# Audio tower kernel: attention sums normalised in their own layout with transferred reciprocals, and one product for both diagonal blocks

### What does this kernel compute?

```python
attn = einsum('bhqd,bhkd->bhqk', q, k) / sqrt(16)          # 8 heads of 16
bias = where(pos <= 0, pos * log(0.9), 0)                  # pos = key - query
attn = softmax(attn + bias, axis=-1)
out  = einsum('bhqk,bhkd->bqhd', attn, v).reshape(batch, seq_len, 128)
h    = h + einsum('bsh,oh->bso', out, w_out) + b_out
```

### Which lines change?

The two halves of the heads stay where TensorE leaves them, in a buffer that is now double. SyncE gathers the sums of weights from the partitions 16, 48, 80 and 112 into 80 rows of 25; VectorE takes their reciprocals; SyncE writes these to DRAM and reads them back, each spread over the 32 partitions of its head. GpSimd multiplies the weighted sums with them. w_out is laid out for this on the host, with zeros between the heads, and the projection takes two products for each 125 tokens instead of one. The projection of a row comes one iteration later, and all that follows it too. The two turns, VectorE's division and ScalarE's copy of the turned sums are gone. Second, the two products that add the diagonal blocks of a head's transposed scores become one, over both blocks. In the diff, signatures and unchanged pieces are left out.

```diff
@@ run_pipeline
-    for i in range(-3, B + 2):
+    for i in range(-3, B + 3):
@@ buffers
-        w_out = sb("w_out", [D, D])
+        w_out = sb("w_out", [D, 2, D])
...
-        o_sb = sb("o_sb", [D, 2, T])
-        o_rec = sb("o_rec", [D, NT, NH])
-        o_n = sb("o_n", [D, NT, NH, HD])
-        ot = sb("ot", [D, T])
+        o_sb = sb("o_sb", [D, 2, 2, T])
+        o_den, o_rec = sb("o_den", [NH * NC, CHUNK]), sb("o_rec", [NH * NC, CHUNK])
+        o_wide = sb("o_wide", [D, 2, T])
+        ot = sb("ot", [D, 2, T])
@@ SyncE
+            def weight_sums(row):
+                sp.wait_ge(s_oev, row.count(2))
+                if row.after(1):
+                    sp.wait_ge(s_rec, row.plus(-1).count())
+                sp.dma_start(o_den[:], o_sb[HD:D:CG, row.u % 2, :, :].rearrange(
+                    "p g (c t) -> p (g c) t", t=CHUNK)).then_inc(s_den, 16)
+
+            def recip_out(row):
+                sp.wait_ge(s_rec, row.count())
+                sp.dma_start(recips[row.u % 2].rearrange("(n t) -> n t", t=CHUNK), o_rec[:]).then_inc(s_rd, 16)
+
+            def recip_rows(row):
+                sp.wait_ge(s_rd, row.count(16))
+                if row.after(1):
+                    sp.wait_ge(s_on, row.plus(-1).count())
+                sp.dma_start(o_wide[:].rearrange("p g t -> p (g t)"),
+                             recips[row.u % 2].rearrange("(j o n) -> j o n", j=HG, o=1).broadcast_to(
+                                 [HG, CG, 2 * T])).then_inc(s_wide, 16)
...
             def iteration(i):
-                here, new, nxt, done = (i.plus(k) for k in (5, 3, 1, -2))
+                here, new, nxt, old, last = (i.plus(k) for k in (5, 3, 1, -1, -2))
+                if last.exists:
+                    recip_rows(last)
                 if new.exists:
                     stack(new)
+                if old.exists:
+                    weight_sums(old)
                 if nxt.exists:
                     max_rows(nxt)
+                if old.exists:
+                    recip_out(old)
+                if last.exists:
+                    spill(last)
                 if begins_group(here) and here.group > 0:
                     normed_rows(here.group)
-                if done.exists:
-                    spill(done)
@@ GpSimd
+            def o_normed(row):
+                pool.wait_ge(s_wide, row.count(16))
+                if row.after(1):
+                    pool.wait_ge(s_prj, row.plus(-1).count())
+                pool.tensor_tensor(ot[:], o_sb[:, row.u % 2, :, :], o_wide[:], ALU.mult).then_inc(s_on, 1)
...
-                scan, ahead, here, done = (i.plus(k) for k in (7, 6, 5, -2))
-                if begins_group(here) and here.group > 0:
-                    normed_low(here.group)
-                    parts_of_x(here.group)
+                scan, ahead, here, last, done = (i.plus(k) for k in (7, 6, 5, -2, -3))
                 if begins_group(scan) and scan.group > 0:
                     differences(scan.group)
                 if done.exists:
                     deviation(done)
+                if last.exists:
+                    o_normed(last)
                 if begins_group(ahead) and ahead.group > 0:
                     deviation_of_inputs(ahead.group)
+                if begins_group(here) and here.group > 0:
+                    normed_low(here.group)
+                    parts_of_x(here.group)
@@ ScalarE
-                act.copy(h_all[0:P, row.u, :], ps_tail[0:P, 0:NT * D]).then_inc(s_h2, 1)
+                act.copy(h_all[0:P, row.u, :], ps_tail[0:P, NT * D:2 * NT * D]).then_inc(s_h2, 1)
...
-                if row.after(1):
-                    act.wait_ge(s_oq, row.plus(-1).count())
-                act.copy(o_sb[:, g, :], ps_o[:, 0:T]).then_inc(s_oev, 1)
-
-            def o_turned_out(row):
-                act.wait_ge(s_ot, row.count())
-                if row.after(1):
-                    act.wait_ge(s_prj, row.plus(-1).count())
-                act.copy(ot[:], ps_tail[:, 0:T]).then_inc(s_otb, 1)
+                if row.after(2):
+                    act.wait_ge(s_on, row.plus(-2).count())
+                act.copy(o_sb[:, row.u % 2, g, :], ps_o[:, 0:T]).then_inc(s_oev, 1)
...
+                    if h == 6 and last.exists:
+                        h2_out(last)
-                    if h == 5 and old.exists:
-                        o_turned_out(old)
-                    if h == 7 and old.exists:
-                        h2_out(old)
@@ VectorE
-            def o_normed(row):
-                dve.wait_ge(s_oq, row.count())
-                o = ps_tail[0:P, :].rearrange("p (t h d) -> p t h d", t=NT, h=NH)
-                dve.reciprocal(o_rec[0:P, :, :], o[:, :, :, HD]).then_inc(s_rec, 1)
-                dve.wait_ge(s_rec, row.count())
-                rec = o_rec[0:P, :, :].rearrange("p t (h o) -> p t h o", o=1).broadcast_to([P, NT, NH, HD])
-                dve.tensor_tensor(o_n[0:P, :, :, :], o[:, :, :, 0:HD], rec, ALU.mult).then_inc(s_on, 1)
+            def recip(row):
+                dve.wait_ge(s_den, row.count(16))
+                if row.after(1):
+                    dve.wait_ge(s_wide, row.plus(-1).count(16))
+                dve.reciprocal(o_rec[:], o_den[:]).then_inc(s_rec, 1)
...
-                    if h == 0 and done.exists:
-                        dve.wait_ge(s_h2, done.count())
-                        stats(done, lambda t: h_all[0:P, done.u, t * D:(t + 1) * D], st2, s_st2)
-                    if h == 1 and done.exists:
+                    if h == 0 and done.exists:
                         dve.wait_ge(s_st2, done.count(NT))
                         aggregate(done, st2, mv2, ve2, s_ag2, s_ve2)
-                    if h == 4 and old.exists:
-                        o_normed(old)
+                    if h == 7 and last.exists:
+                        dve.wait_ge(s_h2, last.count())
+                        stats(last, lambda t: h_all[0:P, last.u, t * D:(t + 1) * D], st2, s_st2)
+                    if h == 5 and old.exists:
+                        recip(old)
@@ TensorE
                 for t in range(NT):
-                    dst = ps_st[h % 2][0:P, t * T:(t + 1) * T]
-                    pe.matmul(dst, head(1, row, h, ROWS_ALL, t * P, P), head(0, row, h, ROWS_ALL, 0, T),
-                              start=True, stop=True)
-                    last = pe.matmul(dst[:, t * P:(t + 1) * P], identb[0:P, 0:P], diag[0:P, t, :],
-                                     start=False, stop=True, skip_group_check=True)
-                last.then_inc(s_st, 1)
+                    pe.matmul(ps_st[h % 2][0:P, t * T:(t + 1) * T], head(1, row, h, ROWS_ALL, t * P, P),
+                              head(0, row, h, ROWS_ALL, 0, T), start=(t == 0), stop=(t == NT - 1),
+                              skip_group_check=True)
+
+                blocks = ps_st[h % 2][0:P, 0:(NT + 2) * P].rearrange("p (a t) -> p a t", t=P)[:, 0:NT + 2:NT + 1, :]
+                pe.matmul(blocks, identb[0:P, 0:P], diag[0:P, :, :],
+                          start=False, stop=True, skip_group_check=True).then_inc(s_st, 1)
...
-            def turn_to_tokens(row):
-                if row.plus(4).exists:
-                    pe.wait_ge(s_vsb, row.plus(4).count())
-                else:
-                    pe.wait_ge(s_h2, row.plus(-1).count())
-                pe.wait_ge(s_oev, row.count(2))
-                for t in range(NT):
-                    for g in range(2):
-                        last = pe.transpose(ps_tail[0:P, (2 * t + g) * D:(2 * t + g + 1) * D],
-                                            o_sb[:, g, t * P:(t + 1) * P], identf[:])
-                last.then_inc(s_oq, 1)
-
-            def turn_o(row):
-                pe.wait_ge(s_on, row.count())
-                turn(ps_tail, lambda t: o_n[0:P, t, :, :].rearrange("p h d -> p (h d)")).then_inc(s_ot, 1)
-
             def project(row):
-                pe.wait_ge(s_otb, row.count())
+                pe.wait_ge(s_on, row.count())
+                if row.after(1):
+                    pe.wait_ge(s_h2, row.plus(-1).count())
...
-                    dst = ps_tail[0:P, t * D:(t + 1) * D]
-                    pe.matmul(dst, ot[:, t * P:(t + 1) * P], w_out[:], start=True, stop=False)
+                    dst = ps_tail[0:P, (NT + t) * D:(NT + t + 1) * D]
+                    for g in range(2):
+                        pe.matmul(dst, ot[:, g, t * P:(t + 1) * P], w_out[:, g, :], start=(g == 0), stop=False)
...
-                    if h == 4 and old.exists:
-                        turn_to_tokens(old)
+                    if h == 5 and last.exists:
+                        project(last)
-                    if h == 5 and old.exists:
-                        turn_o(old)
-                    if h == 7 and old.exists:
-                        project(old)
```

More of the change, by code:

```diff
@@ L38 @@
 H_RING = 4
+CHUNK = 25
+NC = T // CHUNK
 PIECE = 2 * D
@@ L149, in begins_group, with attention_phase @@
     return row.exists and row.u % U == 0
```

(59 more changed lines are left out.)

### What does the profiler show before the change?

The page is one execution under the profiler, slowest core; times in us unless marked ns, Lnnn a source line. Parts: engine busy times, 40 slices in busy tenths (PEclk is TensorE's granted clock), DMA queues, the critical chain, the costliest instruction groups (busy, mean ns, idle before and its releaser), DMA issues. The chain is left out here.

```text
span 1062.2 us, 29481 instructions
## 1 busy us (share of the span) xinstructions
PE 1002.8 (94%) x10088; PEld 821.1 (77%) x10088; DVE 867.6 (82%) x1979; ACT 750.1 (71%) x1839; POOL 188.4 (18%) x324
## 2 busy tenths in 40 slices
PE   3799999999999999999999999689999999999997
PEld 2577777777777777777777777368888888888886
DVE  6788888888888888888888886268888888888886
ACT  2277777777777777777777877357777777777775
POOL 4232232232231241241242121100000000000000
PEclk8599999999999999999999999779999999999999
DMA  2312322322322322322322221101111111111111
GB/s 51 95 50 78 89 57 75 89 60 73 91 59 75 90 60 73 89 62 73 86 63 75 79 68 32 36 5 48 48 50 48 46 47 49 50 48 46 47 50 40
DMA packets 115000, 65.03 MB, mean 61 GB/s; under 512 B 74632, under 2 KB 113808, under 8 KB 114860
## 3 DMA queue, kind: packets, MB, share of 16 engines
q1 hardware_dynamic: 114140, 62.94, 21.9%
q10 hardware_dynamic: 720, 0.20, 0.1%
HBM read 15.36 MB, written 16.38 MB: 30 GB/s over the span
## 5 line engine op out<-in xcount | busy, mean ns | idle before, releaser
L745 DVE TENSOR_REDUCE mx<-ps_s 125x2 f32<-125x500 f32 x512 | 333.1, 672 | 85.4 <-PE ps_s L911 83.4
L571 ACT ACTIVATE pt<-ps_st 125x500 f32<-125x500 f32 x512 | 296.7, 596 | 91.7 <-PE ps_st L938 89.7
L1146 ACT ACTIVATE hid<-ps_h,b_sel 128x250 f32<-128x250 f32 x512 | 198.1, 470 | 60.8 <-PE ps_h L1286 60.4
L936 PE MATMUL ps_st<-stacks 100*125 100x250 bf16 x1024 | 233.5, 280 | 1.0 <-ACT pt L571 0.3
L911 PE MATMUL ps_s<-stacks 96*125 96x250 bf16 x1024 | 201.0, 279 | 11.8 <-DVE mx L745 10.2
L938 PE MATMUL ps_st<-bf_consts 125*125 125x125 bf16 x1024 | 198.6, 220 | 0.0
L1286 PE MATMUL ps_h<-xt_all,ws 128*128 128x250 bf16 x1536 | 186.8, 271 | 0.0
L1296 PE MATMUL ps_e<-hid_h,ws 128*128 128x250 bf16 x1024 | 185.2, 270 | 0.2 <-DVE hid_l L1219 0.2
L936 PEld LDWEIGHTS ps_st<-stacks 100*125 100x125 bf16 x1024 | 140.2, 137 | 29.3 <-ACT pt L571 21.3
L1286 PEld LDWEIGHTS ps_h<-xt_all,ws 128*128 x1536 | 149.8, 98 | 16.0 <-issue 0.2
L1219 DVE TENSOR_TENSOR hid_l<-hid,hid_h 128x1000 bf16<-128x1000 f32 x128 | 153.7, 1201 | 4.5
(11 more groups left out here) (176 smaller groups left out, 1363.5 us busy)
## 6 DMA issues: line engine op xcount, KB each, us to landing
stacks<-parts SPq DMA_DIRECT2D x384, 62.5 KB, 2.6
h_rows<-h_all SPq DMA_DIRECT2D x64, 125.0 KB
h_ring<-h_rows SPq DMA_DIRECT2D x64, 125.0 KB
out_h<-out_sb SPq DMA_DIRECT2D x64, 125.0 KB
wf<-in_w SPq DMA_DIRECT2D x16, 256.0 KB, 3.4
xq_rows<-xq SPq DMA_DIRECT2D x48, 62.5 KB
xe_rows<-xe SPq DMA_DIRECT2D x48, 62.5 KB, 2.4
x_raw<-in_x SPq DMA_DIRECT2D x16, 125.0 KB, 3.6
```

The costliest lines, as they stand in the source:

```text
L571: act.activation(pt[0:P, h, :, :].rearrange("p a t -> p (a t)"), ps_st[h % 2][0:P, 0:NT * T], ACT.Exp, scale=LAMBDA).then_inc(s_exp, 1)
L745: dve.tensor_reduce(mx[0:P, h * NT:(h + 1) * NT], ps_s[h % 2][0:P, 0:NT * T].rearrange("p (a t) -> p a t", a=NT), AX_X, ALU.max).then_inc( ...
L936: pe.matmul(dst, head(1, row, h, ROWS_ALL, t * P, P), head(0, row, h, ROWS_ALL, 0, T), start=True, stop=True)
L1146: last = act.activation(hid[:, k, c, :], ps_h[2 * k + half][:, j * T:(j + 1) * T], ACT.Gelu, bias=b1_sel[:, c, k, b:b + 1])
```

### What were the times without the change?

| | |
|---|---|
| median of 3 runs | 1064.22 us (1063.13 to 1064.5) |
| the profiled execution | 1064.38 us, span 1062.2 us |
| PE busy | 1002.8 us, 94% |
| PEld busy | 821.1 us, 77% |
| DVE busy | 867.6 us, 82% |
| ACT busy | 750.1 us, 71% |
| POOL busy | 188.4 us, 18% |
| mean granted TensorE clock | 0.97 |

### What happened to the run time?

The edit cost 29.0% of the run time.

The changed kernel took 1372.63 us (median of 4 runs, 1364.95 to 1376.89) against 1063.68 us: a ratio of 1.2895, 95% interval 1.2871 to 1.2919. That is 309 us slower.

What follows compares the result with a forecast made beforehand. Taking TensorE as the bound where the change acts, it summed 1064 - 27 (TensorE) + 16 (SyncE's queue) + 5 (drain) = 1058, less about 6 us for closing idle gaps: 1052 us, range 1030 to 1084.

Steps and rivals of the forecast that it cites:

- TensorE bound the kernel before: Attention rows, 400 to 500 us: TensorE is the bound, busy 97.85 of 100 us, VectorE 86.3, ScalarE 77.0.
- 27 us off TensorE: Attention rows: two turns go, two w_out products come, diagonal products merge; together 0.43 us a row, 27 us over 64 rows.
- The merged product: Diagonal blocks of the heads' scores: one product streams the same columns, saving an estimated 0.015 us a head, 0.12 a row.
- GpSimd's multiplication off the path: Attention rows: GpSimd gains a multiplication that lies off the path; no time was counted for it.
- Landings of about 2 us: SyncE's queue: twelve more transfers in four rows, chained through the reciprocal, land in about 2 us; a small one took 1.7.
- The gather: SyncE's queue: among the added transfers chained through the reciprocal, taken at landings of about 2 us.
- What stands in line: SyncE's in-order queue: some 42 issues in four rows, about 0.65 us each, 27 us besides waits; twelve more add 8 us.
- the strongest way to the other side: SyncE's chain (recip rows, six stack issues, sums out, reciprocal, back) sets the pace, 10.3 us a row; about 1090 us.
- 16 us for the fuller queue: Rows moving a group's inputs: stack, sums, maxima go out some 3 us late; 1.0 us in four rows, 16 in all.
- The drain: Last row: draining it through three transfers adds 5 us, partly at low clock.

### Why was the prediction wrong?

The main cause of the 309 us is a closed circle through SyncE's queue, with a slow transfer in it: the spread, which reads the reciprocals back from DRAM and writes each to the 32 partitions of its head. In each iteration SyncE issued the spread, then had to reach the spill of the same row (the transfer of its result to DRAM), which waits until that row is multiplied, projected and copied, and only behind the spill could it issue the next spread. In the drain of the last rows the circle is bare: 6.9 us from the spread's issue to GpSimd's product, 4.1 us to the spill, 0.4 us to the next spread, 11.4 us a row. In the full phase it was 14.3 us in four circles that were followed, 7.4, 5.0 and 1.9 us, and 14.7 us a row from 200 to 600 us, against 9.9 us before.

The runs give the shares. The changed kernel with the same 250 KB read from 128 plain runs of the input, instead of from four runs each repeated 32 times, took 1162 us instead of 1373 (one run): 211 us go with the transfer's shape. With the three transfers of the sums also moved to ScalarE's queue it took 1108 us, and with the spill one iteration later as well 1060 us, 0.3% under the kernel before. These steps were taken one upon the other, so each share holds in that order only. With the spill one iteration later alone, and the slow spread kept, the changed kernel took 1271 us, 101 us less (one run). The three runs that read the input for the spread leave out the division by the right sums, so they show where the time goes, and not a finished kernel. What the slow spread costs when both the transfers and the spill are moved was not run.

The prediction's steps, one by one:

- **TensorE bound the kernel before.** Right for the kernel before; the forecast then carried it over to the changed one. There TensorE waited 191 us for GpSimd's product.
- **27 us off TensorE.** Too large. With the transfers and the spill moved, the stretch of the exponentials took 609.4 us instead of 623.4, 14 us less; the longer drain took 9 us of it back (36.0 instead of 27.0 us from the last exponential to the experts' choices). The merged product alone was worth 2.5 us where I took 8.
- **GpSimd's multiplication off the path.** In the changed kernel it stood in the circle, 1.24 us of each row, behind the spread and ahead of the projection. Once the queue was relieved it cost nothing that can be seen.
- **Landings of about 2 us.** This is the step that failed, together with the spill's wait, which the forecast left out (see what stands in line). It was read off one transfer of 0.5 KB that took 1.7 us, and used for a gather and for a spread of 250 KB. From the spread's issue to GpSimd's product it was 6.9 us in an almost empty drain and 7.6 us in the median of all rows. Read from 128 plain runs the same step took 3.7 us, and cut into four transfers of 32 partitions each 3.9 us. The bytes were not the trouble, nor that a run is read 32 times, which the four transfers do too: what differs is into how many shares a transfer is split. The trace's packets show four shares that end one by one, on average 2.1 packets of 2000 bytes under way, and 5.35 us (median) for the 128 of them. Four shares of 32 packets of 82 ns would take 2.6 us back to back, and the first ended after 2.6 us; why the last took 4.9 us in the drain is open.
- **The gather.** It is only 8 KB, but it was issued on the same queue behind the spread. In the drain it was waited for 4.4 us, to 0.14 us after the end of the spread's wait, and VectorE lost 206 us in this wait in all. With the spread cured by the four transfers, VectorE could start 2.0 us (median) after the gather's issue: this landing was about what I took, where no slow transfer stood ahead of it.
- **What stands in line.** I counted issues, and named the chain of spread, stack, gather, reciprocal and way out as the strongest way to the other side, 1090 us. The chain was real: with the slow spread cured and the spill moved, but the chain and its issues left on SyncE (three more issues a row among them), the kernel still took 1159 us. But I had left out that the spill waits in the same queue for a result of the same spread. That is what closed the circle, and the trace of the kernel before could not show it; the order of the calls in the new code did.
- **16 us for the fuller queue.** The size was near, and the place was right. Three small transfers more a row, for which nobody waited, cost the kernel before 22 us (1086 instead of 1064). TensorE's new wait for the maxima came once in a group of four rows, 12.2 us in ten times, or 1.2 us a group where I took 1.0.
- **The drain.** 5 us foreseen, 15 us measured.

The clock made it worse: in the stretch from 400 to 500 us it was granted at 0.83 on average, where it had been 1.00. One wait shows how: TensorE stood idle for 2.97 us until 432.76, and from 432 to 440 us the granted clock was 0.50, the lower of its two levels (1.2 GHz); four records of the projection took 1.22 us there and 0.70 us at 1.00 (at 951.74). The projection stands in the circle, so this lengthens it: from GpSimd's product to the spill it was 5.6 us in that row (431.47 to 437.11) and 3.8 us in the next (445.16 to 449.00), at 1.00, though other work of the row lies between too. The low clock comes as a consequence, since it was back at 1.00 in the kernel without the waits. How many of the 309 us are its own was not separated.

The Trainium skill, page "DMA: Bandwidth & Descriptors", section "Why a DMA increments its semaphore by 16 and not by 1", says that a transfer runs on the largest number of DMA engines up to 16 that divides the slowest dimension of both sides. The source here is four runs, each repeated 32 times, so by that rule four engines carry all of it; the trace agrees, with four shares for this spread and sixteen for the one from 128 plain runs. The same section says that these are the lowest-numbered ones; the gather, with four partitions as its source's slowest dimension, would then share them with the spread. The trace agrees as far as it goes: in the drain each of the gather's four bunches of packets starts within 0.02 us of the end of one of the spread's shares, the last at 972.57. The numbers of the engines are not in it.

### What carries over to other kernels?

When a step moves from an engine to transfers, write down the queue's issues in order with what each waits for, and look for a wait on something that an earlier issue of the same iteration starts: that is a circle, and its length is the pace, however idle the engines are. Time a transfer by one of the same shape, above all the outermost dimension of a broadcast source, and not by a smaller one of another shape. And put a small transfer that somebody waits for on a queue that has no large one ahead of it.

### What did the runs show of the hardware that was not expected?

- The same 250 KB into the same 128 partitions with one issue took 3.7 us from the issue to the product that waits for it when read from 128 plain runs, and 7.6 us when read from four runs repeated 32 times (medians of 64 rows). The first ended in sixteen shares, the second in four.
- A gather of 8 KB from four partitions took 4.4 us to land behind such a spread in the drain, its packets in four bunches right behind the spread's four shares. With the spread in four transfers it took 2.0 us (median).
- SyncE takes about 0.6 us to issue even a transfer of 8 KB, and three of these a row cost a kernel 22 us although its queue had some time left.
- GpSimd's product over 128x500 took 1.24 us a row and cost nothing that can be seen once its inputs came in time.
